# One product of 256 columns for a context tile's high part, and the addition of two half sums

## Chip, cores and metric

The kernel runs on one core of a Trainium2 chip. The metric is the device time of one execution in microseconds; the time before is 469.51 us, the median of 3 runs (467.02 to 473.10).

## Reference

Three blocks follow one another on 4 batches of 128 tokens with 128 features, each with a residual sum: cross attention with 16 heads over a context of 2048 rows with one null key, an attention with squared scores, and a layer of experts. The change lies in the cross attention, and of that in the weighted sum over the context:

```python
sim = jnp.einsum('bhid,bhjd->bhij', q * scale, k)
attn = jax.nn.softmax(sim, axis=-1)
out = jnp.einsum('bhij,bhjd->bhid', attn, v)
out = out.transpose(0, 2, 1, 3).reshape(b, n, h * d)
out = out @ Wo
return _ln(out, lno_s, lno_b)
```

Everything is float32.

## The kernel before, in words

The matrices of keys and values are folded into the query side and the output side, so that each head works on the normalised context itself: scores are products of a folded query with the context, and the softmax averages the context's rows; a 128x129 matrix of the head (`wvo`) then makes the head's contribution to the output. There are 64 heads (4 batches of 16); a head is one pair of batch and head, with 128 queries and 2048 context rows (16 tiles of 128 rows).

To be exact enough with float16 products, each float32 operand is split into a high and a low float16 part. `c_of(b, 0)` and `c_of(b, 1)` are the high and the low part of a batch's context, parts 2 and 3 the same transposed. The exponentials are split in the same way into `ph` and `pl`, and the DMA transposes both into `pT[:, slot, 0]` (high) and `pT[:, slot, 1]` (low), with three slots for consecutive heads. Three products are kept of the four: high by high, low context by high exponentials, high context by low exponentials.

All five engines follow orders written out by hand, with semaphores between them. The main loop runs over the heads i = 0 to 63. In round i each engine does this:

- TensorE (L1439 on): scores of head i in two halves of 1024 context rows, six products of 512 columns each (`scores`, L1366), as soon as the exponentials have freed a region of PSUM; the output product of head i - 4 (`to_output`, L1417), which waits for VectorE's copy; then the weighted sum of head i - 3: `average_hi` (L1397) waits for the transposed high exponentials and makes 32 products, `average_lo` (L1410) waits for the transposed low exponentials and makes 16. All 48 add up in the columns 0 to 127 of the head's PSUM bank, 6 or 7 in turn. Ahead of the scores some rounds have a further product or 8 transposes of context tiles (`turn_tiles`, L1353).
- VectorE (L1110 on): maxima of the scores of head i (`head_max`, L878: two reductions of 128x1024 and a small minimum), the addition of head i - 4 into the output (`add_head`, L902: denominator, reciprocal, a fused multiply and add), some other work of the round (`between`, L1045), and the copy of the weighted sum of head i - 3 from PSUM into `osb` (`sum_out`, L895; the copy is L900). `step` gives an instruction a count and `settle` waits for it.
- ScalarE (L622 on): exponentials of head i from PSUM (L520) and their high parts (L529), and some other work.
- GpSimd (L416 on): low parts of the exponentials by subtraction (`low_parts`, L357; L365), which wait for the high parts and for the transfer that read the same buffer two heads ago, and some other work.
- SyncE (L308 on): the two DMA transposes of head i (L284, L288) and, in some rounds, a load of expert weights.

After the loop TensorE mixes the last heads' sums with the scores of the second attention (L1603 to L1632), and VectorE's order there is written out as well (L1153 to L1165). The output product writes the columns 128 to 256 of the head's bank.

Of the kernel before, what the change touches and what calls it, by code (L numbers as in the profile page):

```python
# [21 lines left out]
ALU = mybir.AluOpType  # L22
# [6 lines left out]
P = 128  # L29
B = 4  # L30
NCTX = 2048
JT = NCTX // P
NT = B * JT
H, DH = 16, 64
# [27 lines left out]
def build(nc, x, ctx_in, mask, Wq, Wkv, Wo, w1, w2, vectors, spread, squares, rope, out):  # L62
    with ExitStack() as ctx:
        def sb(name, shape, dt=F32):
            return ctx.enter_context(nc.sbuf_tensor(name, shape, dt))
# [3 lines left out]
        def S(name):  # L69
            if name not in sems:  # L70
                sems[name] = ctx.enter_context(nc.semaphore(name))
            return sems[name]
# [11 lines left out]
        pT = ring[:, :].bitcast(F16).rearrange("p (s w t q) -> p s w t q", s=3, w=2, t=JT)  # L84
        absorb = sb("absorb", [P, H, P])
        wvo = sb("wvo", [P, H, P + 1])
        xnT = sb("xnT", [P, W])
        osb = sb("osb", [P, 2, P])
        y3 = sb("y3", [P, B, P])

        def c_of(b, which):
            return cs[:, b % 3, which]
# [74 lines left out]
        ps = ctx.enter_context(nc.psum_tensor("ps", [P, 8, 512], F32))  # L167
# [43 lines left out]
        def by_parity(banks):  # L211
            return banks.rearrange("p (o j n) -> p o j n", o=2, n=P)
# [4 lines left out]
        def o_bank(h):  # L217
            return 6 + h % 2
# [35 lines left out]
        T, V, A, G = nc.tensor, nc.vector, nc.scalar, nc.gpsimd  # L254
# [439 lines left out]
        def _(dve):  # L694
            n = [0]

            def step(ins):

                n[0] += 1
                ins.then_inc(S("dve_step"), 1)  # L700

            def settle():
                dve.wait_ge(S("dve_step"), n[0])
# [191 lines left out]
            def sum_out(h):  # L895

                dve.wait_ge(S("o_mm"), h + 1)
                if h >= 2:
                    dve.wait_ge(S("zh_mm"), h - 1)
                V.tensor_copy(osb[:, h % 2, :], ps[:, o_bank(h), 0:P]).then_inc(S("o_out"), 1)  # L900

            def add_head(h):  # L902

                b, zh = h // H, ps[:, o_bank(h), P:2 * P + 1]
                dve.wait_ge(S("pnull"), h // 4 + 1)
                dve.wait_ge(S("zh_mm"), h + 1)
                step(V.tensor_scalar(den[:, h:h + 1], zh[:, P:P + 1], pnull[:, h:h + 1], None, op0=ALU.add))  # L907
                settle()
                step(V.reciprocal(rden[:, h:h + 1], den[:, h:h + 1]))  # L909
                settle()  # L910
                if h:
                    dve.wait_ge(S("y_acc"), h)
                else:
                    dve.wait_ge(S("c0_ready"), 1)
                V.scalar_tensor_tensor(out=y3[:, b, :], in0=zh[:, 0:P], scalar=rden[:, h:h + 1],  # L915
                                       in1=y3[:, b, :] if h % H else c0[:, :], op0=ALU.mult,
                                       op1=ALU.add).then_inc(S("y_acc"), 1)
# [192 lines left out]
            for i in range(NHEADS):  # L1110
# [16 lines left out]
                if i >= 4:  # L1127
                    add_head(i - 4)
# [19 lines left out]
                if i >= 3:  # L1148
                    sum_out(i - 3)
# [3 lines left out]
            parts_out(0)  # L1153
            parts_out(1)
            add_head(60)
            sum_out(61)
            rope_sum(1)
            add_head(61)
            rope_high(1)
            rope_low(1, 0)  # L1160
            rope_low(1, 1)
            sum_out(62)
            add_head(62)
            sum_out(63)
# [3 lines left out]
            last, first = slice(3, 4), slice(0, 3)  # L1168
# [105 lines left out]
        def _(pe):  # L1274
            def mm(o, a, b_, start=True, stop=True, **k):
                return T.matmul(o, a, b_, start=start, stop=stop, **k)  # L1276
# [5 lines left out]
            for t in range(HT):  # L1282
                last = T.transpose(PAIR4[:, t * P:(t + 1) * P], wq[:, t * P:(t + 1) * P], ident[:, :])
            last.then_inc(S("wqT_mm"), 1)
            for b in range(B):
                pe.wait_ge(S("xn_ready"), b + 1)
                last = T.transpose(ps[:, 6, b * P:(b + 1) * P], xn[:, b, :], ident[:, :])
# [4 lines left out]
            for t in range(HT):  # L1292
                last = mm(SC[0][:, t * P:(t + 1) * P], wkv[:, t * P:(t + 1) * P], lmat[:, :])
# [5 lines left out]
            for odd in range(2):  # L1299
                r = slice(odd * DH, (odd + 1) * DH)  # L1300
                for h in range(odd, H, 2):
                    last = mm(by_parity(psf[:, 2048:4096])[:, odd, h // 2, :], wqT[r, h // 2, :], wkT[r, h // 2, :])
# [36 lines left out]
            for b in range(B):  # L1339

                last = mm(ps[:, 0, b * H:(b + 1) * H], xnT[:, b * P:(b + 1) * P], nullm[:, :])
# [55 lines left out]
            def average_hi(h):  # L1397

                b, s = h // H, h % 3
                out_ = ps[:, o_bank(h), 0:P]  # L1400
                if h % H == 0:
                    pe.wait_ge(S("c_den"), b + 1)
                if h >= 2:
                    pe.wait_ge(S("y_acc"), h - 1)
                pe.wait_ge(S(f"phT{h % 2}"), 16 * (h // 2 + 1))
                for t in range(JT):
                    mm(out_, c_of(b, 0)[:, t, :], pT[:, s, 0, t, :], start=t == 0, stop=False)
                    mm(out_, c_of(b, 1)[:, t, :], pT[:, s, 0, t, :], start=False, stop=False)

            def average_lo(h):  # L1410
                b, s = h // H, h % 3
                pe.wait_ge(S(f"plT{h % 2}"), 16 * (h // 2 + 1))
                for t in range(JT):
                    last = mm(ps[:, o_bank(h), 0:P], c_of(b, 0)[:, t, :], pT[:, s, 1, t, :], start=False, stop=t == JT - 1)
                last.then_inc(S("o_mm"), 1)

            def to_output(h):  # L1417
                pe.wait_ge(S("o_out"), h + 1)
                mm(ps[:, o_bank(h), P:2 * P + 1], osb[:, h % 2, :], wvo[:, h % H, :]).then_inc(S("zh_mm"), 1)

            def tokens_T(g, bank):
                for k, b in enumerate(batches(g)):
# [16 lines left out]
            for i in range(NHEADS):  # L1439
# [23 lines left out]
                if i >= 4:  # L1463
                    to_output(i - 4)
# [5 lines left out]
                elif i == 1:  # L1470
# [3 lines left out]
                    for k in range(4):  # L1474
                        last = T.transpose(ps[:, 5, k * P:(k + 1) * P], aw_in[:, k, :], ident[:, :])
# [8 lines left out]
                else:  # L1484
# [17 lines left out]
                    elif i == 60:  # L1502
                        pe.wait_ge(S("qkv_ready"), 2)
                    average_hi(i - 3)
                    average_lo(i - 3)
                    if i == 3:
                        pe.wait_ge(S("ql_ready"), 6)
# [99 lines left out]
            parts_T(0)  # L1607
            parts_T(1)
            to_output(60)
            average_hi(61)  # L1610
            pe.wait_ge(S("p32_ready"), UNITS)
            scores2(0)
            scores2(1)
            pe.wait_ge(S("stT1"), 1)
            scores2(2)
            average_lo(61)
            to_output(61)
            average_hi(62)
            scores2(3)
            average_lo(62)  # L1620
            to_output(62)
            pe.wait_ge(S("st_lo"), 4)
# [101 lines left out]
```

## Time and profile before

| | |
|---|---|
| median of the runs | 469.51 us (467.02 to 473.10) |
| profiled execution | 469.47 us |
| its span | 467.7 us, mean granted TensorE clock 0.960 |
| busy | TensorE 431.0, VectorE 400.2, ScalarE 341.3, GpSimd 324.1 us |
| the main loop | from about 57 to 430 us |

Times in the timeline are microseconds from the start of the span. PE is TensorE, PEld its loads of weights, DVE VectorE, ACT ScalarE, POOL GpSimd, SP SyncE. A matmul's row in the timeline includes the run through the array, so the spacing of starts tells the rate and the duration does not. All products that go through the helper `mm` have the line L1276; the names tell them apart: `ps<-ring,cs` are the products of the weighted sums, `ps<-cs,qh` and `ps<-cs,ql` the scores, `ps<-wvo,osb` the output products. "Idle before" is the time in which an engine stood, with what ended it. An instruction's busy time contains time in which it has begun and can't go on.

### The profile page before, as it was taken

Reading aid. Unit: us, or ns where it says so; the run is one execution under the profiler, and the core shown is the slowest. Engines: PE = TensorE matmul, PEld = TensorE weight load, DVE = VectorE, ACT = ScalarE, POOL = GpSimd, SP = SyncE. Lnnn points to the kernel's source line nnn. Section 1 sums busy time; section 2 is a strip of 40 time slices with the busy share of each in tenths; the row PEclk is TensorE's granted clock in tenths of the full one; section 3 lists DMA queues with packets and bytes.
Section 4 is the critical chain, followed back from the end, with each engine's and each line's share of the span. In section 5 each row is a group of like instructions: output and inputs, shape, how many; then the busy total and the mean of one; then the engine's idle time right before and its main releaser. Section 6 shows DMA issues by size and latency. Waiting matters only on the chain.

```text
span 467.7 us, 11767 instructions
## 1 busy us (share of the span) xinstructions
PE 431.0 (92%) x4719; PEld 322.4 (69%) x4719; DVE 400.2 (86%) x841; ACT 341.3 (73%) x431; POOL 324.1 (69%) x193
## 2 busy tenths in 40 slices
PE   3888989999999999999999999999999979998574
PEld 3755557667777777777777777777777767777454
DVE  5649889988998999999999999999899999875753
ACT  2446845888777698987877998889777977895332
POOL 1133638676777897777779987778988999885210
PEclk9769999999999999999999999999999999999767
DMA  8904787999999999999999999999999999994000
GB/s 267 365 2 90 148 168 136 185 183 170 170 178 186 192 177 197 179 193 195 203 189 193 202 207 200 198 207 210 203 198 201 201 182 170 193 193 60 1 1 24
DMA packets 276750, 79.71 MB, mean 170 GB/s; under 512 B 267431, under 2 KB 274392, under 8 KB 276312
## 3 DMA queue, kind: packets, MB, share of 16 engines
q1 hardware_dynamic: 274696, 76.87, 90.8%
q10 hardware_dynamic: 2000, 2.10, 1.4%
q8 instruction: 37, 0.61, 0.5%
q14 instruction: 17, 0.14, 0.1%
HBM read 11.58 MB, written 0.26 MB: 25 GB/s over the span
## 4 chain that ended last, share of the span: by engine, by line
PE 67%; DVE 21%; DMA 6%; issue 3%; ACT 1%; POOL 1%; ACTq 0%; DVEq 0%
PE ps L1276 65%; DVE mx L882 6%; DMA ring<-pl 5%; DVE cs L860 2%; DMA cs<-in_Wkv 2%; DVE absorb L732 1%; PE ps L1362 1%; POOL pl L365 1%; DVE pnull L893 1%; PE ps L1311 1%; DVE den L907 1%; DVE y L915 1%; DVE osb L900 1%; DVE absorb L924 1%; DVE rden L909 1%
## 5 line engine op out<-in xcount | busy, mean ns | idle before, releaser
L365 POOL TENSOR_TENSOR pl<-pw,ph 128x1024 f16<-128x1024 f32 x128 | 271.0, 2138 | 87.0 <-ACT ph L529 61.8
L520 ACT ACTIVATE pw<-ps,negm 128x1024 f32<-128x1024 f32 x128 | 135.5, 1110 | 71.8 <-DVE negm L886 71.7
L1276 PE MATMUL ps<-ring,cs 128*128 128x128 f16 x3072 | 182.7, 219 | 0.3 <-DMA ring<-pl 0.3
L1276 PEld LDWEIGHTS ps<-ring,cs 128*128 128x128 f16 x3072 | 176.9, 98 | 2.3 <-issue 0.6
L882 DVE TENSOR_REDUCE mx<-ps 128x1 f32<-128x1024 f32 x128 | 153.6, 1219 | 14.1 <-PE ps L1276 11.7
L1276 PE MATMUL ps<-cs,qh 128*128 128x512 f16 x512 | 144.1, 383 | 4.0 <-ACT pw L520 1.7
L529 ACT ACTIVATE ph<-pw 128x1024 f16<-128x1024 f32 x128 | 128.0, 1054 | 2.8 <-DMA ring<-ph 2.8
L1276 PEld LDWEIGHTS ps<-cs,qh 128*128 128x128 f16 x512 | 48.1, 99 | 55.9 <-issue 10.1
L1276 PE MATMUL ps<-cs,ql 128*128 128x512 f16 x256 | 77.4, 384 | 0.0
L1276 PEld LDWEIGHTS ps<-cs,ql 128*128 128x128 f16 x256 | 25.3, 99 | 31.0 <-issue 1.4
L1276 PEld LDWEIGHTS ps<-wvo,osb 128*128 128x128 f32 x128 | 23.4, 190 | 16.1 <-DVE osb L900 8.4
L1276 PE MATMUL ps<-wvo,osb 128*128 128x129 f32 x128 | 25.8, 283 | 4.7 <-DVE osb L900 4.6
L900 DVE COPY osb<-ps 128x128 f32<-128x128 f32 x64 | 18.0, 281 | 7.5 <-PE ps L1276 6.4
L915 DVE SCALAR_TENSOR_TENSOR y<-ps,rden,y 128x128 f32<-128x128 f32 x60 | 21.1, 351 | 2.1
L860 DVE TENSOR_TENSOR cs<-cx,cs 128x508 f16<-128x508 f32 x12 | 20.1, 1679 | 0.0
L542 ACT ACTIVATE cx<-cx,ln_col 128x128 f32<-128x128 f32 x48 | 20.1, 485 | 0.0
L1276 PE MATMUL ps<-xnT,absorb 128*128 128x512 f32 x32 | 17.7, 645 | 2.2 <-DVE ql L808 2.0
L886 DVE TENSOR_SCALAR negm<-mx,nneg 128x1 f32<-128x1 f32 x64 | 17.5, 273 | 2.3
L893 DVE TENSOR_TENSOR pnull<-negm,nneg 128x4 f32<-128x4 f32 x16 | 18.5, 1155 | 0.0
L907 DVE TENSOR_SCALAR den<-ps,pnull 128x1 f32<-128x1 f32 x64 | 13.4, 209 | 1.5 <-PE ps L1276 1.3
L806 DVE TENSOR_SCALAR qh<-ps,qbias 128x512 f16<-128x512 f32 x13 | 9.7, 747 | 4.1 <-PE ps L1276 4.1
L345 POOL TENSOR_SCALAR cx<-cx,mv,rmask 128x128 f32<-128x128 f32 x2 | 1.8, 915 | 16.1 <-DVEq L788 16.1
(212 smaller groups left out, 398.1 us busy)
## 6 DMA issues: line engine op xcount, KB each, us to landing
cx<-in_ctx SPq DMA_DIRECT2D x3, 1024.0 KB, 12.9
cx<-in_w SPq DMA_DIRECT2D x8, 256.0 KB, 3.2
cs<-in_w SPq DMA_DIRECT2D x8, 256.0 KB, 3.8
cx<-in_ctx SPq DMA_DIRECT2D x2, 512.0 KB, 7.4
cs<-in_Wkv ACTq DMA_DIRECT2D x2, 512.0 KB, 9.1
ring<-ph SPq DMA_TRANSPOSE x64, 4.8
ring<-pl SPq DMA_TRANSPOSE x64, 4.9
cs<-in_Wo ACTq DMA_DIRECT2D x1, 512.0 KB, 13.0
```

The source lines that it names most:

```text
L365: G.tensor_tensor(pl[:, i % 2, keys], pw[:, unit % 4, :], ph[:, i % 2, keys], ALU.subtract).then_inc(S("pl_ready"), 1)
L520: A.activation(pw[:, unit % 4, :], region(unit), ACT.Exp, bias=negm[:, i:i + 1]).then_inc(S("p32_ready"), 1)
L529: A.activation(ph[:, i % 2, half * UK:(half + 1) * UK], pw[:, unit % 4, :], ACT.Copy).then_inc(S("ph_ready"), 1)
L542: last = A.activation(cx[:, at, :], cx[:, at, :], ACT.Identity, bias=ln_col[:, b, 1, t:t + 1], scale=ln_col[:, b, 0, t:t + 1])
L860: V.tensor_tensor(c_of(b, 1)[:, t0:t0 + 4, 1:P], cx[:, b * JT + t0:b * JT + t0 + 4, 1:P], c_of(b, 0)[:, t0:t0 + 4, 1:P], ALU.subtract).the ...
L882: V.tensor_reduce(mx[:, i % 2, half:half + 1], region(unit), op=ALU.max, axis=AX_X, negate=True).then_inc(S("dve_step"), 1)
L886: V.tensor_scalar(negm[:, i:i + 1], mx[:, i % 2, 0:1], mx[:, i % 2, 1:2], nneg[:, i:i + 1], op0=ALU.min, op1=ALU.min).then_inc(S("m_ready" ...
L893: V.tensor_tensor(pnull[:, heads], negm[:, heads], nneg[:, heads], ALU.subtract).then_inc(S("null_arg"), 1)
L900: V.tensor_copy(osb[:, h % 2, :], ps[:, o_bank(h), 0:P]).then_inc(S("o_out"), 1)
L907: step(V.tensor_scalar(den[:, h:h + 1], zh[:, P:P + 1], pnull[:, h:h + 1], None, op0=ALU.add))
L915: V.scalar_tensor_tensor(out=y3[:, b, :], in0=zh[:, 0:P], scalar=rden[:, h:h + 1], in1=y3[:, b, :] if h % H else c0[:, :], op0=ALU.mult, o ...
L1276: return T.matmul(o, a, b_, start=start, stop=stop, **k)
```

## The change

The high part of a context tile meets both kinds of exponentials in one product of 256 columns: the left 128 columns of the bank get the sum over the high exponentials by the high context, the right 128 columns the sum over the low exponentials by the high context. The low context by the high exponentials goes to the right half too. Tile 0 of the high context is left as two products of 128 columns, since the first opens the bank. A head has 33 products, then, 18 of 128 columns and 15 of 256, and 17 of them come ahead of the wait for the low exponentials. VectorE copies the left half into `osb` and then adds the right half. The output product writes the columns 256 to 384.

```diff
@@ sum_out(h)
-                V.tensor_copy(osb[:, h % 2, :], ps[:, o_bank(h), 0:P]).then_inc(S("o_out"), 1)
+                step(V.tensor_copy(osb[:, h % 2, :], ps[:, o_bank(h), 0:P]))
+                settle()
+                V.tensor_tensor(osb[:, h % 2, :], osb[:, h % 2, :], ps[:, o_bank(h), P:2 * P], ALU.add).then_inc(S("o_out"), 1)
@@ add_head(h)
-                b, zh = h // H, ps[:, o_bank(h), P:2 * P + 1]
+                b, zh = h // H, ps[:, o_bank(h), 2 * P:3 * P + 1]
@@ average_hi(h)
+                mm(out_, c_of(b, 0)[:, 0, :], pT[:, s, 0, 0, :], start=True, stop=False)
                 for t in range(JT):
-                    mm(out_, c_of(b, 0)[:, t, :], pT[:, s, 0, t, :], start=t == 0, stop=False)
-                    mm(out_, c_of(b, 1)[:, t, :], pT[:, s, 0, t, :], start=False, stop=False)
+                    mm(ps[:, o_bank(h), P:2 * P], c_of(b, 1)[:, t, :], pT[:, s, 0, t, :], start=False, stop=False)
@@ average_lo(h)
-                for t in range(JT):
-                    last = mm(ps[:, o_bank(h), 0:P], c_of(b, 0)[:, t, :], pT[:, s, 1, t, :], start=False, stop=t == JT - 1)
+                mm(ps[:, o_bank(h), P:2 * P], c_of(b, 0)[:, 0, :], pT[:, s, 1, 0, :], start=False, stop=False)
+                for t in range(1, JT):
+
+                    last = mm(ps[:, o_bank(h), 0:2 * P].rearrange("p (w q) -> p w q", w=2), c_of(b, 0)[:, t, :],
+                              pT[:, s, :, t, :], start=False, stop=t == JT - 1)
@@ to_output(h)
-                mm(ps[:, o_bank(h), P:2 * P + 1], osb[:, h % 2, :], wvo[:, h % H, :]).then_inc(S("zh_mm"), 1)
+                mm(ps[:, o_bank(h), 2 * P:3 * P + 1], osb[:, h % 2, :], wvo[:, h % H, :]).then_inc(S("zh_mm"), 1)
```

## Rows read from the trace of the kernel before

**Rows 1.** The page: busy time by engine, and the chain by engine.

```profile
PE 431.0 (92%) x4719; PEld 322.4 (69%) x4719; DVE 400.2 (86%) x841; ACT 341.3 (73%) x431; POOL 324.1 (69%) x193
...
PE 67%; DVE 21%; DMA 6%; issue 3%; ACT 1%; POOL 1%; ACTq 0%; DVEq 0%
```

**Rows 2.** Timeline, one head on TensorE: start us, us, engine, line, operation, names, shapes, count.

```profile
150.93 0.39 PE L1276 MATMUL ps<-wvo,osb 128*128 128x129 f32 x2
...
151.15 2.84 PE L1276 MATMUL ps<-ring,cs 128*128 128x128 f16 x48
...
153.83 0.59 PE L1276 MATMUL ps<-cs,qh 128*128 128x512 f16 x2
...
156.42 0.39 PE L1276 MATMUL ps<-wvo,osb 128*128 128x129 f32 x2
```

**Rows 3.** Timeline of VectorE; then L915: ns min/median/max, first and last start.

```profile
163.58 0.21 DVE L907 TENSOR_SCALAR den<-ps,pnull 128x1 f32<-128x1 f32 x1
163.82 0.16 DVE L909 RECIPROCAL rden<-den 128x1 f32<-128x1 f32 x1
...
211.00 0.28 DVE L900 COPY osb<-ps 128x128 f32<-128x128 f32 x1
211.20 0.68 DVE L867 COPY cs<-ps 128x1024 f16<-128x1024 f16 x1
...
435.37 0.28 DVE L978 TENSOR_TENSOR ql<-ps,rowb 128x128 f32<-128x128 f32 x1
...
L915 DVE SCALAR_TENSOR_TENSOR y<-ps,rden,y x60: 349/350/354, 74.4 to 429.5; 128x128 f32<-128x128 f32 x60
```

**Rows 4.** Waits of VectorE, 57 to 161 us: total us, times, longest.

```profile
DVE qh L806 <- PE ps L1276: 4.1, 8, 0.8
DVE mx L882 <- PE ps L1276: 3.1, 8, 0.6
```

**Rows 5.** Waits of VectorE, 161 to 360 us, then 360 to 415 us.

```profile
DVE mx L882 <- PE ps L1276: 3.0, 7, 1.0
...
DVE mx L882 <- PE ps L1276: 2.3, 4, 1.0
```

**Rows 6.** Timeline of GpSimd and VectorE; group of L860, 161 to 360 us; L860 overall.

```profile
161.68 4.22 POOL L365 TENSOR_TENSOR pl<-pw,ph 128x1024 f16<-128x1024 f32 x2
...
164.29 1.63 DVE L849 TENSOR_TENSOR ln_col<-ln_col,mcol 128x8 f32<-128x8 f32 x1
...
L860 DVE TENSOR_TENSOR cs<-cx,cs 128x508 f16<-128x508 f32 x8 | 15.6, 1951 | 0.0
...
L860 DVE TENSOR_TENSOR cs<-cx,cs x12: 667/1640/2640, 100.8 to 307.7; 128x508 f16<-128x508 f32 x12
```

**Rows 7.** Waits of GpSimd, 161 to 217 us, then 217 to 360 us.

```profile
POOL pl L365 <- ACT ph L529: 7.3, 6, 1.7
...
POOL pl L365 <- DMA ring<-pl: 21.4, 14, 2.7
```

**Rows 8.** The chain (start us, us), then the timeline of TensorE, 236 to 245 us.

```profile
236.87 6.23 DMA ring<-pl
...
240.88 1.95 PE L1276 MATMUL ps<-ring,cs 128*128 128x128 f16 x32
...
243.14 1.07 PE L1276 MATMUL ps<-ring,cs 128*128 128x128 f16 x16 [0.31 <-DMA ring<-pl]
```

**Rows 9.** Who waited for L900; waits of TensorE's loads, 415 to 430 us; timeline there.

```profile
  PEld ps L1276: 8.4, 11
...
PEld ps L1276 <- DVE osb L900: 2.4, 4, 0.9
...
424.78 1.95 PE L1276 MATMUL ps<-ring,cs 128*128 128x128 f16 x32
...
424.98 1.02 ACT L666 ACTIVATE ql<-ps 128x1024 f16<-128x1024 f16 x1 [1.42 <-PE ps L1516]
```

## The prediction

> **What bounds the kernel now.** I read the page first: TensorE is busy 92% of the span, VectorE 86%, and the chain that ended last lies on TensorE for 67% and on VectorE for 21% [rows 1]. So two engines have to be followed. In the timeline of TensorE the reader is to look at one plain head: the 48 products of a head start at 151.15, the 12 score products at 153.83 and the next output product at 156.42 us [rows 2]. The 48 products thus take 153.83 - 151.15 = 2.68 us, 55.8 ns each, the 12 score products 2.59 us, 216 ns each, and a head 156.42 - 150.93 = 5.49 us with no hole. By 512 columns in 216 ns, a column costs at most 0.42 ns, and 128 columns 54 ns: of each product about 2 to 2.5 ns is not columns.
>
> Next the waits of VectorE, by stretch. From 57 to 161 us (heads 0 to 16) it waits for TensorE in every head, 4.1 + 3.1 = 7.2 us in 16 waits [rows 4]. From 161 to 360 us (34 heads) it waits only 3.0 us, and from 360 to 415 (9 heads) 2.3 us [rows 5]. So in the second half VectorE has no idle time of its own, while 11 times in the whole trace TensorE stood for the copy of L900 [rows 9].
>
> But its busy time there isn't all work. The 128x8 multiplication of L849 at 164.29 took 1.63 us and ended at 165.92; GpSimd's two subtractions ran from 161.68 to 165.90 [rows 6]. The same form on 128x508 elements takes 0.67 us at its shortest, 1.95 us on the mean of 8 in this stretch [rows 6]. An instruction of VectorE whose inputs both lie in SBUF stands until the running GpSimd instruction has ended. These 8 alone hold 8 x (1.95 - 0.67) = 10.2 us of such standing.
>
> **The change, part by part.** TensorE: a head goes from 48 products of 128 columns to 18 of 128 and 15 of 256. The columns are 6144 as before, so what goes is 15 products' fixed part: 15 x 2.5 ns = 0.037 us a head. Bounds: nothing, if a product over two pieces of 128 columns runs a little worse than one over a single piece; and all that isn't columns, 2.68 - 6144 x 0.42 ns = 2.68 - 2.59 = 0.09 us a head. I take 0.037.
>
> VectorE: a head gets one more instruction, an addition of 128x128 from PSUM and SBUF into SBUF, behind a wait for the copy. The nearest row is the addition of this form and size at 435.37, 0.28 us [rows 3]. The wait costs what the reciprocal's costs behind the denominator: 163.58 + 0.21 = 163.79 against a start at 163.82, 0.03 us. Copy and next instruction start 0.20 us apart today (211.00 and 211.20). After the change the addition starts 0.28 + 0.03 = 0.31 us after the copy, and what follows it 0.20 us later: +0.31 us a head, for VectorE and for the output product that waits. The addition has one input in PSUM; the fused form of L915, which has that too, lasts 349 to 354 ns in 60 instances [rows 3], so it doesn't stand for GpSimd. Bounds for the step: 0.20 us (no more than an issue), and 0.35 + 0.03 = 0.38 us (the fused form's length). Queued behind it are the next head's maxima, then the exponentials of ScalarE.
>
> The order of the products: today 32 products come ahead of the wait for the low exponentials, 32 x 55.8 ns = 1.79 us; then 17 do, 0.95 us. The wait is reached 0.84 us earlier and 1.73 us of work, not 0.89, lie behind it. Before, only one head stood there: the transfer issued at 236.87 landed at 243.10, while the 32 products had begun at 240.88 [rows 8]. There the wait grows by up to 0.84 us; elsewhere the transfer mostly lands earlier.
>
> **The sum, by stretch.** It stands against the profiled execution, 469.47 us, of which 467.7 are the span; the median of the runs shown is 469.51, so the two can be read as one.
>
> Heads 0 to 16: 17 x 0.31 = 5.3 us lie in the 7.2 us that VectorE waits. TensorE sets the pace and gains 17 x 0.037: -0.6 us.
>
> 161 to 217 us (10 heads): no waits to speak of, but nearly every head has an instruction that stands for GpSimd. In this stretch GpSimd waits for ScalarE [rows 7], and so follows VectorE's maxima of the head before. What VectorE loses in one head is taken up by the shorter standing; what the head before lost is not. The lateness grows in every second head: 10 / 2 x 0.31 = 1.6 us.
>
> 217 to 360 us (24 heads): here GpSimd starts 14 times when a transfer of the low exponentials has landed, 21.4 us of waiting [rows 7]. The end for which VectorE stands is then set by transfers and not by VectorE, and a later copy costs standing, not time: 0. If that cover is gone, 24 x 0.31 = 7.4 us less the waits. The longer wait for low exponentials falls into lateness that is there already: +0.1 us.
>
> 360 to 415 us (9 heads): 2.8 us against 2.3 us of waits and more standing: +0.4 us.
>
> The last four heads (415 to 430 us): TensorE waits for the copy in each of them [rows 9], so 4 x 0.31 = 1.2 us show in full. Also, the last head's products ahead of the wait begin at 424.78 and would end 0.84 us earlier than today, at about 425.8; the scores behind them need the copy of L666, which ends at 424.98 + 1.02 = 426.00. TensorE stands for those 0.2 us, and the longer rest comes behind it: +0.2, less 4 x 0.037. Together +1.3 us.
>
> Sum: -0.6 + 1.6 + 0 + 0.1 + 0.4 + 1.3 = +2.8 us, 469.5 + 2.8 = **472.3 us**.
>
> **The rivals.** *The standing covers nothing* (slower). If GpSimd always follows VectorE, by way of maxima, exponentials and high parts, its end moves as VectorE's does, and each 0.31 us from 161 us on is carried in full: 34 x 0.31 - 3.0 = 7.5 us to 360 us, 9 x 0.31 - 2.3 = 0.5 to 415, and with the ends +1.3 and -0.6 that is +8.7 us, 478.2. With a step of 0.38 us it is (34 + 9 + 4) x 0.07 = 3.3 more, 481.5. It decides from the point where VectorE's lateness passes the 14 waits of GpSimd for transfers. For it: VectorE has no idle time there [rows 5]. Against it: those 14 waits [rows 7].
>
> *TensorE gains what isn't columns* (faster). With 0.09 us a head in 60 heads, and VectorE's addition hidden but in the last four: -5.4 + 1.3 = -4.1 us, 465.4. For it: 15 of a head's 48 weight loads go with their products. Against it: products of 512 columns show the same fixed part as those of 128 [rows 2], and from 161 us on VectorE gives no room for it.
> The Trainium skill (TensorE: Matmul & The Clock Gate, Back-to-back issue gap) states more: in a stream of pairs of load and product the spacing is set by both, about 81 ns at 128 columns and 131 ns at 512. By it the change would save an estimated 48 x 81 - (18 x 81 + 15 x 98) = 960 ns a head on TensorE (98 ns lies between its two figures for 256 columns). The measured 55.8 and 216 ns [rows 2] contradict both figures, the first from below and the second from above, so the row decides.
>
> *The half sums aren't what is paid for, the order is*: each head from 217 to 360 us stands for its low exponentials. Price: at most once 0.84 us and a part again wherever the transfers catch up, some 3 us for 24 heads, 475.5. For it: transfers take up to 6.2 us there. Against it: one wait in 64 heads [rows 8], and a later TensorE leaves them more time.
>
> **How the numbers follow.** The forecast, 472.3, with its own range 469 to 475.5, has 0.50; the full carry 0.25, about half of it beyond 2%; TensorE's gain 0.13, a quarter of it beyond 2%; the order 0.12. Two per cent, 9.4 us, is about what a measurement of this kernel can tell from no change. Slower by more than that: 0.5 x 0.25 and a little from the others, 0.15; faster by more: 0.03; within: 0.82. The range leaves out the upper part of the full carry and the lower part of TensorE's gain, about one in ten each: 467 to 480.
>
> **What would show it.** Right steps show as follows: products of 256 columns start 109 ns apart (up to 114 would cancel the gain); the new addition lasts 0.28 us in all 64 heads; VectorE's waits for TensorE before 161 us fall from 7.2 to about 2 us; the mean of L860's instructions falls below 1.95 us, as the standing takes up lateness; the waits of GpSimd for transfers from 217 to 360 us shrink, and the last four heads take 1.3 us longer. The forecast is wrong if L860's mean stays as it is and the maxima come 0.3 us later with each head after 161 us (then the full carry holds), or if heads from 161 us on are shorter than 5.49 us.

## The result, and the profile after

The changed kernel takes 466.39 us in the median (462.24 to 471.63, 20 runs) against 469.09 us (464.92 to 473.1, 20 runs) of the kernel before: ratio 0.9949, 95% interval 0.9926 to 0.9972. In two later comparisons on other occasions the same file gave 0.9938 (0.9902 to 0.9974) and 0.9979 (0.9943 to 1.0015). So it is a small gain, some 0.2 to 0.6%; the last of the three intervals takes in no change. Executions over 1.5% above a kernel's fastest are left out of the ratios, so a ratio can differ from that of the two medians. The forecast was a small loss, 472.3 us, and 466.39 lies 0.6 us under the lower end of its range. The profiled execution took 468.66 us with a span of 466.8 (before: 469.47 and 467.7).

The page of the kernel after, busy time and chain, answers to [rows 1]:

```profile
PE 428.4 (92%) x3759; PEld 307.3 (66%) x3759; DVE 402.7 (86%) x905; ACT 340.2 (73%) x431; POOL 323.7 (69%) x193
...
PE 67%; DVE 26%; issue 3%; DMA 2%; ACT 1%; ACTq 0%; DVEq 0%
```

Here is the first surprise to see: 64 additions of 0.287 us are 18.4 us, yet VectorE's busy time rose by only 402.7 - 400.2 = 2.5 us. Some 16 us of what was counted as busy before were not work.

One head in TensorE's timeline (start us, us), to set beside [rows 2]:

```profile
151.59 0.39 PE L1278 MATMUL ps<-wvo,osb 128*128 128x129 f32 x2
151.82 2.81 PE L1278 MATMUL ps<-ring,cs 128*128 128x128 f16 x33
154.46 0.59 PE L1278 MATMUL ps<-cs,qh 128*128 128x512 f16 x2
...
157.05 0.39 PE L1278 MATMUL ps<-wvo,osb 128*128 128x129 f32 x2
```

The 33 products take 154.46 - 151.82 = 2.64 us where 48 took 2.68, and the head 157.05 - 151.59 = 5.46 us where it took 5.49. The addition in VectorE's timeline, and its group with who waited for it, to set beside [rows 3] and [rows 9]:

```profile
212.33 0.28 DVE L900 COPY osb<-ps 128x128 f32<-128x128 f32 x1
212.64 0.29 DVE L902 TENSOR_TENSOR osb<-osb,ps 128x128 f32<-128x128 f32 x1
212.85 0.68 DVE L867 COPY cs<-ps 128x1024 f16<-128x1024 f16 x1
```

```profile
L902 DVE TENSOR_TENSOR osb<-osb,ps x64: 286/286/289, 62.3 to 427.8; 128x128 f32<-128x128 f32 x64
...
  PEld ps L1278: 10.1, 12
  PE ps L1278: 5.8, 7
```

The addition starts 0.31 us after the copy and the next instruction 0.21 us after that. VectorE's waits (total us, times, longest), first 57 to 161 us, then 161 to 360 and 360 to 415 us, against [rows 4] and [rows 5]:

```profile
DVE qh L806 <- PE ps L1278: 2.0, 4, 1.2
DVE mx L882 <- PE ps L1278: 1.5, 3, 0.7
...
DVE mx L882 <- PE ps L1278: 3.0, 6, 0.9
...
DVE mx L882 <- PE ps L1278: 1.4, 2, 0.7
```

The 7.2 us of the first stretch went to 3.5. From 161 to 360 us the waits did not shrink at all: 3.0 us both times, although 34 x 0.31 = 10.5 us of work came in. It came out of the standing for GpSimd, as the group of L860 shows (161 to 360 us; count, total and mean ns, against [rows 6]):

```profile
L860 DVE TENSOR_TENSOR cs<-cx,cs 128x508 f16<-128x508 f32 x8 | 12.4, 1550 | 0.0
```

1951 ns became 1550. Over the whole span I took, for each instruction of VectorE without an input in PSUM, its duration less the shortest duration of its operation and shape: 76 us before, 62 us after. Some 8 us of either sum are no standing: the 64 instances of L886 take 0.27 us each, where another line of that shape takes 0.15. GpSimd's waits, first 161 to 217 us and then 217 to 360 us, against [rows 7]:

```profile
POOL pl L365 <- ACT ph L529: 10.8, 8, 2.2
...
POOL pl L365 <- ACT ph L529: 18.5, 15, 2.5
POOL pl L365 <- DMA ring<-pl: 2.6, 5, 0.8
```

So the waits for transfers, 21.4 us in 14 waits before, are nearly gone, and waits for ScalarE stand in their place: GpSimd now mostly follows VectorE and ScalarE. TensorE at head 31, where [rows 8] show its only wait for low exponentials, runs through:

```profile
241.09 0.39 PE L1278 MATMUL ps<-wvo,osb 128*128 128x129 f32 x2
241.32 2.81 PE L1278 MATMUL ps<-ring,cs 128*128 128x128 f16 x33
243.96 0.59 PE L1278 MATMUL ps<-cs,qh 128*128 128x512 f16 x2
```

Last, the output products of heads 59 to 63 (in brackets what TensorE stood for), against [rows 9], and ahead of them the first and the last of these five in the kernel before:

```profile
410.95 0.39 PE L1276 MATMUL ps<-wvo,osb 128*128 128x129 f32 x2
...
428.45 0.49 PE L1276 MATMUL ps<-wvo,osb 128*128 128x129 f32 x2
```

```profile
408.91 0.39 PE L1278 MATMUL ps<-wvo,osb 128*128 128x129 f32 x2
...
414.40 0.49 PE L1278 MATMUL ps<-wvo,osb 128*128 128x129 f32 x2 [1.58 <-DVE osb L902]
...
418.90 0.49 PE L1278 MATMUL ps<-wvo,osb 128*128 128x129 f32 x2 [0.71 <-DVE osb L902]
...
423.18 0.49 PE L1278 MATMUL ps<-wvo,osb 128*128 128x129 f32 x2 [0.71 <-DVE osb L902]
...
428.13 0.49 PE L1278 MATMUL ps<-wvo,osb 128*128 128x129 f32 x2 [0.38 <-DVE osb L902]
```

From head 59 to head 63 these are 428.13 - 408.91 = 19.22 us, against 428.45 - 410.95 = 17.50 us before: the end costs 1.7 us.

**Where the time went, by stretch.** A trace of this kernel has a mark in each head, the start of its output product. The change of the time between two marks against the profile of before is the price of the stretch. The table gives it in us, for the kernel after and for experiments that are told below. The columns: the forecast; the kernel after, in its first, second and third profile; the kernel before, profiled again; the new products without the addition; the addition without the new products; the new order alone.

| heads (us) | forecast | after | after, second | after, third | before, again | products only | addition only | order only |
|---|---|---|---|---|---|---|---|---|
| 0 to 16 (66-162) | -0.6 | -0.89 | -0.88 | -0.87 | 0.00 | -0.97 | 0.00 | 0.00 |
| 16 to 26 (162-218) | +1.6 | -0.01 | +0.01 | +0.01 | -0.08 | -0.46 | +0.35 | -0.08 |
| 26 to 50 (218-357) | +0.1 | -1.42 | -1.61 | -1.49 | 0.00 | -0.68 | -0.87 | +0.35 |
| 50 to 59 (357-411) | +0.4 | -1.21 | +0.92 | -1.42 | -0.44 | -1.62 | +0.29 | +0.59 |
| 59 to 63 (411-428) | +1.3 | +1.72 | +1.49 | +1.71 | +0.45 | +0.29 | +1.49 | +0.23 |
| sum | +2.8 | -1.81 | -0.07 | -2.06 | -0.07 | -3.44 | +1.26 | +1.08 |

The column of the kernel before, again, says how far to trust a cell: up to 218 us within 0.1 us; to 357 us it came back within 0.01 at this mark but was up to 0.3 off between; from there on some 0.5 us at these marks and up to 1.2 between. This is the better case. In 357 to 411 us the second profile of the kernel after lies 2.1 us above the first, and in 218 to 357 us two experiments that run the same instructions up to head 59 (the reduction, alone and with the last heads in the old form) came out 1.6 us apart. So single cells of a few tenths are sure up to 218 us alone. The start of the loop is left out of the table: head 0 begins anywhere from 0.5 us earlier to 2.6 us later among these profiles, for a reason that is none of the change (the last section).

### The profile page after: what moved, and what is told of

Read it like the earlier page. It is cut to its first block, busy times and chain, and to the rows that moved or that the text cites. A ratio compares the mean times of both kernels' runs of the same rounds, so it can differ in the third digit from the quotient of the medians.

```text
span 466.8 us, 9911 instructions
## 1 busy us (share of the span) xinstructions
PE 428.4 (92%) x3759; PEld 307.3 (66%) x3759; DVE 402.7 (86%) x905; ACT 340.2 (73%) x431; POOL 323.7 (69%) x193
## 4 chain that ended last, share of the span: by engine, by line
PE 67%; DVE 26%; issue 3%; DMA 2%; ACT 1%; ACTq 0%; DVEq 0%
PE ps L1278 64%; DVE mx L882 9%; DVE pnull L893 2%; DMA cs<-in_Wkv 2%; DVE ln_col L849 1%; PE ps L1364 1%; DVE osb L902 1%; DVE osb L900 1%; DVE y L917 1%; DVE den L909 1%; DVE absorb L732 1%; PE ps L1313 1%; DVE rden L911 1%; DVE ql L1003 1%; DVE absorb L932 1%
## 5 line engine op out<-in xcount | busy, mean ns | idle before, releaser
L1278 PE MATMUL ps<-ring,cs 128*128 128x128 f16 (+1 forms) x2112 | 180.1, 243 | 0.0
L1278 PEld LDWEIGHTS ps<-ring,cs 128*128 128x128 f16 x2112 | 158.2, 98 | 11.1 <-issue 0.6
L1278 PEld LDWEIGHTS ps<-cs,qh 128*128 128x128 f16 x512 | 49.9, 99 | 57.4 <-issue 11.3
L1278 PEld LDWEIGHTS ps<-wvo,osb 128*128 128x128 f32 x128 | 23.4, 190 | 17.6 <-DVE osb L902 10.1
L900 DVE COPY osb<-ps 128x128 f32<-128x128 f32 x64 | 18.1, 282 | 7.6 <-PE ps L1278 6.3
L902 DVE TENSOR_TENSOR osb<-osb,ps 128x128 f32<-128x128 f32 x64 | 18.4, 287 | 2.2
L893 DVE TENSOR_TENSOR pnull<-negm,nneg 128x4 f32<-128x4 f32 x16 | 19.5, 1216 | 0.0
L886 DVE TENSOR_SCALAR negm<-mx,nneg 128x1 f32<-128x1 f32 x64 | 17.5, 273 | 2.3
L860 DVE TENSOR_TENSOR cs<-cx,cs 128x508 f16<-128x508 f32 x12 | 16.8, 1396 | 0.0
```

Of the source, the lines that this page charges most:

```text
L886: V.tensor_scalar(negm[:, i:i + 1], mx[:, i % 2, 0:1], mx[:, i % 2, 1:2], nneg[:, i:i + 1], op0=ALU.min, op1=ALU.min).then_inc(S("m_ready" ...
L893: V.tensor_tensor(pnull[:, heads], negm[:, heads], nneg[:, heads], ALU.subtract).then_inc(S("null_arg"), 1)
L900: step(V.tensor_copy(osb[:, h % 2, :], ps[:, o_bank(h), 0:P]))
L902: V.tensor_tensor(osb[:, h % 2, :], osb[:, h % 2, :], ps[:, o_bank(h), P:2 * P], ALU.add).then_inc(S("o_out"), 1)
```

## The experiments

Three theories were put against each other. A: the fixed part of the products is gained in every head, and the addition is paid for only in a few places and at the end (ahead of the first experiments A had the end alone; the single step told next was added after them). B: the new order of the products, and transfers that come earlier by it, made the difference. C: from 161 us on each addition is carried in full. Diffs are against the kernel after unless something else is said.

**The addition alone.** The 48 products of the kernel before, the low ones into the right half, then copy and addition.

```diff
-                mm(out_, c_of(b, 0)[:, 0, :], pT[:, s, 0, 0, :], start=True, stop=False)
                 for t in range(JT):
+                    mm(out_, c_of(b, 0)[:, t, :], pT[:, s, 0, t, :], start=t == 0, stop=False)
                     mm(right, c_of(b, 1)[:, t, :], pT[:, s, 0, t, :], start=False, stop=False)
...
+                for t in range(JT):
+                    last = mm(right, c_of(b, 0)[:, t, :], pT[:, s, 1, t, :], start=False, stop=t == JT - 1)
```

> The 48 products of 128 columns and their order are those of before; only the second half sum and VectorE's addition are there. Theory A (TensorE's fixed part of a product is what was gained, 0.037 us a head, and the addition costs only in the last four heads): no gain, +1 to +2.5 us on before, 470 to 471.5 us where before is 469.1; heads between 161 and 360 us still 5.49 us where TensorE sets the pace. Theory B (the order of the products or earlier transfers made the gain): also no gain, so this run alone doesn't tell A from B. Theory C (the addition is carried in full from 161 us on): +8 us, 477.

Measured: 469.58 us, ratio to the kernel before 1.0017 (0.9980 to 1.0053). By the times alone that is no difference, and theory C's 8 us is excluded; the marks' +1.26 us lies within A's range. The trace says more, since up to head 20 it stands on the trace of before to 0.03 us: twenty heads with 0.31 us more on VectorE each, and nothing on TensorE. Then there is one step of 0.32 us, at head 21, and nothing more up to head 30. It can be seen in two timelines. The kernel before:

```profile
178.46 4.22 POOL L365 TENSOR_TENSOR pl<-pw,ph 128x1024 f16<-128x1024 f32 x2 [1.87 <-DMA ring<-pl]
...
180.75 1.95 DVE L893 TENSOR_TENSOR pnull<-negm,nneg 128x4 f32<-128x4 f32 x1
...
186.44 0.35 DVE L915 SCALAR_TENSOR_TENSOR y<-ps,rden,y 128x128 f32<-128x128 f32 x1
186.73 1.40 DVE L860 TENSOR_TENSOR cs<-cx,cs 128x508 f16<-128x508 f32 x1
...
188.05 0.28 DVE L900 COPY osb<-ps 128x128 f32<-128x128 f32 x1
...
186.85 0.62 PE L1362 MATMUL ps<-ident,cs 128*128 128x128 f16 x8
```

and the kernel with the addition alone:

```profile
178.48 4.22 POOL L365 TENSOR_TENSOR pl<-pw,ph 128x1024 f16<-128x1024 f32 x2 [1.80 <-DMA ring<-pl]
...
181.20 1.52 DVE L893 TENSOR_TENSOR pnull<-negm,nneg 128x4 f32<-128x4 f32 x1
...
186.79 0.35 DVE L917 SCALAR_TENSOR_TENSOR y<-ps,rden,y 128x128 f32<-128x128 f32 x1
187.08 1.26 DVE L860 TENSOR_TENSOR cs<-cx,cs 128x508 f16<-128x508 f32 x1
...
188.26 0.28 DVE L900 COPY osb<-ps 128x128 f32<-128x128 f32 x1
...
187.20 0.62 PE L1364 MATMUL ps<-ident,cs 128*128 128x128 f16 x8
```

VectorE reaches the subtraction at 180.75 later by 0.45 us, and it lasts 1.52 instead of 1.95: the two end at 182.70 and 182.72, 0.02 us after GpSimd's (178.46 + 4.22 = 182.68, and 182.70). The lateness is gone, as GpSimd itself had started when a transfer landed, and not later than before. One addition later (at 183.57) the sum y ends at 187.14 instead of 186.79. The transposes of TensorE wait for that bank, and had started 0.06 us behind it: no reserve, so they move by 0.35. L860 then takes up 0.14 of it. Behind this step TensorE itself is 0.35 us later, and the later heads have that as reserve. The Trainium skill (SBUF — State Buffer, Who interferes with whom) says it as a rule: an instruction of VectorE with two inputs in SBUF contends with a GpSimd instruction that reads SBUF, for ports that are an exclusive lock. The trace agrees, by the two ends above; what I had not drawn from it is that the end of such a standing belongs to GpSimd and, where GpSimd's start has not moved, wipes out the lateness of VectorE up to its length.

**The products alone.** VectorE only copies the left half.

```diff
-                step(V.tensor_copy(osb[:, h % 2, :], ps[:, o_bank(h), 0:P]))
-                settle()
-                V.tensor_tensor(osb[:, h % 2, :], osb[:, h % 2, :], ps[:, o_bank(h), P:2 * P], ALU.add).then_inc(S("o_out"), 1)
+                V.tensor_copy(osb[:, h % 2, :], ps[:, o_bank(h), 0:P]).then_inc(S("o_out"), 1)
```

> The products are those of after; VectorE copies the left half alone, so the right half sum is left out of the output. Theory A: the gain of TensorE shows without the cost of the last heads, 64 x 0.037 = 2.4 us below before and about 1.3 us below after: 465 to 466.5 us. Theory C: some 8 us below after.

Measured: 465.92 us, ratio 0.9984 (0.9952 to 1.0016): by itself not told from no change, but the trace shows the gain head by head, -0.97 us to head 16 and -0.46 in the next ten (10 x 0.037 = 0.37, and the wait of 0.08 us that the transposes at 186.85 had is gone too). The gain goes on behind 161 us, where the forecast had stopped counting it. In 218 to 357 us it had reached -2.35 us at head 47; then TensorE stood once for a transfer (waits of TensorE, total, times, longest):

```profile
PE ps L1276 <- DMA ring<-pl: 1.8, 1, 1.8
```

So where VectorE is quicker, the transfers are what comes next, and part of what it could give goes into waiting for them.

**The order alone.** 48 products into one half, in the order of the kernel after, no addition.

```diff
                 for t in range(1, JT):
-                    last = mm(ps[:, o_bank(h), 0:2 * P].rearrange("p (w q) -> p w q", w=2), c_of(b, 0)[:, t, :],
-                              pT[:, s, :, t, :], start=False, stop=t == JT - 1)
+                    mm(out_, c_of(b, 0)[:, t, :], pT[:, s, 0, t, :], start=False, stop=False)
+                    last = mm(out_, c_of(b, 0)[:, t, :], pT[:, s, 1, t, :], start=False, stop=t == JT - 1)
```

> 48 products of 128 columns into one half, no addition, but in the order of after: 17 ahead of the wait for the low exponentials, 31 behind it. Theory A: within 0.5 us of before. Theory B: 2 to 3 us below before, with GpSimd's waits for transfers as short as in after (2.6 us, where before has 25.2).

Measured: 468.51 us, ratio 1.0010 (0.9979 to 1.0042). In the trace nothing moves up to head 20, and the wait at head 31 is gone, 0.48 us; later it loses more than that: 2.2 us at head 40, where TensorE stood 2.17 us for VectorE's copy, and 1.2 at head 54, where its granted clock had fallen (the last section), so that the sum of +1.08 is not the price of the order. GpSimd's waits for transfers from 217 to 360 us fell to 6.9 us, and no gain came with that. Theory B falls as the cause of the gain.

**The last four heads in the old form.**

```diff
+                if h >= LAST:
+                    V.tensor_copy(osb[:, h % 2, :], ps[:, o_bank(h), 0:P]).then_inc(S("o_out"), 1)
+                    return
```

(LAST is 60; their 48 products are those of the kernel before, too.)

> After, but the heads 60 to 63 have the 48 products, their order and the single copy of before. Theory A: the cost of the last heads goes, 1.2 to 1.7 us below after. Theory B and C: as after within 0.5 us.

Measured: 465.97 us, ratio 0.9981 (0.9949 to 1.0013). In the trace heads 59 to 63 take 0.31 us more than before instead of 1.72, and up to head 59 it goes as the kernel after does (-0.89, -0.01, -1.67 and -1.39 in the rows of the table). So 1.4 us of the addition's price sits in the last four heads; in the times, 466.39 and 465.97 came from different comparisons and don't show it.

**The kernel after, again**, and one reduction in its place, two copies and four.

> The changed kernel unaltered, for a second profile and a comparison with the kernel before and with the others of this batch on one chip. Theory A (the products' fixed part is gained, 0.037 us a head, and the addition costs only a single step in 161-217 us and the last four heads): ratio to the kernel before 0.993 to 0.999. GpSimd's waits for transfers, 25.2 us in the profile of before and 2.6 us in that of after: if they are an effect of the change, under 6 us here; if they differ from run to run, anything from 1 to 25 us. Theory C (the addition carried in full from 161 us): 1.015 and more.

Measured: 466.18 us against 468.00, ratio 0.9938 (0.9902 to 0.9974), which bears out A and excludes C. GpSimd's waits for transfers came to 7.3 us, not under 6. In its profile the marks stay within 0.2 us of those of the first up to head 52; then 2.1 us are lost at heads 53 and 54, and with them nearly the whole gain of that execution. Most of the loss is TensorE's granted clock (the last section).

```diff
-                step(V.tensor_copy(osb[:, h % 2, :], ps[:, o_bank(h), 0:P]))
-                settle()
-                V.tensor_tensor(osb[:, h % 2, :], osb[:, h % 2, :], ps[:, o_bank(h), P:2 * P], ALU.add).then_inc(S("o_out"), 1)
+                V.tensor_reduce(osb[:, h % 2, :], ps[:, o_bank(h), 0:2 * P].rearrange("p (w q) -> p q w", w=2), op=ALU.add, axis=AX_X).then_inc(S("o_out"), 1)
```

> Copy and addition become one reduction over the two halves: one instruction of 0.41 us (a reduction of 256 elements took 408 ns in the profile) in place of 282 + 30 + 287 ns, 0.19 us less a head. Theory A (VectorE decides only at a single step of some 0.35 us in 161-217 us and in the last four heads): 4 x 0.19 + 0.2 = about 1 us faster than the changed kernel, ratio to the kernel before 0.990 to 0.997. Theory C (VectorE decides from 161 us on): 47 x 0.19 = 8.9 us faster, ratio 0.975.

Measured: 465.12 us, ratio 0.9941 (0.9905 to 0.9976): 1.1 us below the kernel after by the medians and not told from it by the ratios, as A says, not 9 us faster. Its group, and the output products of heads 59 and 63:

```profile
L900 DVE TENSOR_REDUCE osb<-ps 128x128 f32<-128x256 f32 x64 | 26.6, 415 | 7.1 <-PE ps L1276 5.9 <-DVE mv L715 0.9
...
406.68 0.39 PE L1276 MATMUL ps<-wvo,osb 128*128 128x129 f32 x2
...
424.96 0.49 PE L1276 MATMUL ps<-wvo,osb 128*128 128x129 f32 x2 [0.19 <-DVE osb L900]
```

One instruction of 415 ns does what took 0.6 us. The last four heads take 18.28 us, 0.9 less than with copy and addition, and the step at head 21 is gone (-0.06 there).

Now the other way: VectorE's copy twice, then four times, to find where the cover ends.

```diff
                 step(V.tensor_copy(osb[:, h % 2, :], ps[:, o_bank(h), 0:P]))
                 settle()
+                step(V.tensor_copy(osb[:, h % 2, :], ps[:, o_bank(h), 0:P]))
+                settle()
```

> The copy of the left half is done twice, so VectorE has 0.31 us a head (20 us in all) more than in the changed kernel. Theory A (lateness is taken out of VectorE's standing for GpSimd, of which 48 us are left between 161 and 415 us): heads 0 to 16 hold it (VectorE busy 85.4 of 91 us in 70-161 us, 16 x 0.31 = 5.0 us more), then +0.5 in 161-217 us, +1 to +2 in 217-415 us, +1.3 in the last heads: 2.5 to 4 us more than the changed kernel, standing down by some 14 us to 47 us. Theory C (cover used up by the first addition, from here on each is carried): 47 x 0.31 = 14.6 us more.

Measured: 475.14 us, ratio 1.0135 (1.0089 to 1.0182), 9.0 us above the kernel after of the same comparison. That is between the theories, 2.5 to 4 by A and 14.6 by C.

> The copy of the left half is done four times: 0.93 us a head (59.5 us in all) more on VectorE than in the changed kernel. Theory A: VectorE becomes the bound everywhere: heads 0 to 16 +9 us (14.9 us more against the 5.6 us that VectorE is not busy there), 161-415 us 43 x 0.93 = 40 us less the greater part of the 48 us of standing, so +5 to +25 us, last heads +4: 18 to 38 us more than the changed kernel, and GpSimd's waits no longer come from transfers at all. If the standing covers nothing: 47 x 0.93 + 9 = 53 us more.

Measured: 500.52 us, ratio 1.0589 (1.0521 to 1.0657), 34 us above the kernel after, within A's 18 to 38. The prices of the five stretches of the table are -0.04, +1.66, +0.49, -0.13 and +4.75 us with two copies, and +6.99, +4.36, +9.32, +1.93 and +5.79 with four. (With two copies, 2.15 of the 4.75 us lie between heads 60 and 61, against 0.29 in the kernel after; there TensorE's granted clock was 0.50 from 417.71 to 421.13 us.) Of the 59.5 us that three more copies add, 34 are paid. TensorE's waits for the addition with two copies, with four, and what GpSimd waits for with four:

```profile
PE ps L1280 <- DVE osb L904: 9.1, 10, 2.1
```

```profile
PE ps L1284 <- DVE osb L908: 20.0, 21, 2.7
...
POOL pl L365 <- ACT ph L529: 108.2, 55, 9.1
```

The standing falls as VectorE's work grows: 76 us before, 62 with the addition, 55 with a second copy, 42 with four. The cover is a stock that is drawn down, and each further 0.31 us a head is paid for more dearly: the first some 1.6 us by the marks (-1.81 against -3.44 with the products only), the second 9 and the next two together 25 by the medians. With the second copy A's terms were too small: against the kernel after it cost 0.9 us up to 162 us (expected: nothing), 1.7 to 218 (0.5) and 3.0 to 411 (1 to 2). At the end it cost 3.0 (1.3), but 1.9 of that lie in the one head with the lower clock, so for the end it is not shown.

**The kernel before, again.**

> The kernel before unaltered, for a second profile. Theory A (earlier transfer landings and fewer GpSimd waits for transfers are mostly an effect of VectorE's added time, with run variation): GpSimd's waits for transfers 9 to 25 us as in the kernels without the addition (25.2, 14.7, 9.4), VectorE's standing 67 to 76 us; TensorE's 0.53 us at the low exponentials of head 31 and its 2.7 us at 375 us do not come back at the same heads, as they are due to a late transfer of one run. If they are due to the order of the products before: both come back. Ratio 1 within 0.4%.

Measured: 469.27 us, ratio 1.0008 (0.9972 to 1.0044). GpSimd's waits from 217 to 360 us, in this profile of the kernel before, then in a third one of the kernel after (next experiment), then with the addition alone:

```profile
POOL pl L365 <- DMA ring<-pl: 16.9, 11, 2.9
POOL pl L365 <- ACT ph L529: 6.6, 4, 2.6
```

```profile
POOL pl L365 <- ACT ph L529: 19.4, 16, 2.5
POOL pl L365 <- DMA ring<-pl: 1.5, 3, 0.6
```

```profile
POOL pl L365 <- ACT ph L529: 14.6, 11, 2.3
POOL pl L365 <- DMA ring<-pl: 8.3, 8, 1.9
```

How long GpSimd waits for transfers belongs in the main to the program, though it differs by some 5 us from run to run: 21.4 and 16.9 us before; 2.6, 7.3 and 1.5 in the three profiles after; 8.3 with the addition alone, 6.9 with the order alone, 14.7 with the products alone; 12.6 and 17.6 with the reduction, alone and with the last heads in the old form. The wait at head 31 came back in the kernel before as well and in no other form, against what I expected of a single late transfer; most of the 2.7 us before head 53 did not come back.

**A version with both remedies**: the reduction, and the last four heads in the old form (the two diffs above together).

> One reduction in place of copy and addition, and heads 60 to 63 in the form of the kernel before. Theory A: 0.5 to 1 us for the reduction and 1.3 us for the last heads: 1.5 to 2.5 us faster than the changed kernel, ratio to the kernel before 0.988 to 0.994, and to_output from head 59 to head 63 no later than in the kernel before (+0.3 us at most). Theory C: 10 us faster.

> The changed kernel unaltered, to stand beside the two others on one chip. Ratio to the kernel before 0.992 to 0.998; the step of +0.3 us at head 21 and some +1.5 to +1.8 us from head 59 to head 63 come back in its profile.

Measured: 465.21 us, ratio 0.9935 (0.9902 to 0.9967), and the kernel after beside it 467.20, ratio 0.9979 (0.9943 to 1.0015). The expected 1.5 to 2.5 us are there in the medians, 2.0, but the intervals overlap, so that it beats the kernel after is likely and not shown; that it beats the kernel before is shown. In its trace the last four heads take 0.12 us more than before. But its marks add up to -1.50 us, no more than those of the kernel after: from 218 to 357 us it has +0.97 where the reduction alone has -0.61, with the same instructions up to head 59. Of that, 1.4 us came at heads 32 and 33, where TensorE stood for a transfer and for VectorE's sum; why there in one of the two profiles only was not tried. In the third profile of the kernel after, the step at head 21 (+0.32) and the end (+1.71) came back to 0.01 us.

## Why the prediction was wrong

*What held.* The fixed part of 15 products, 0.037 us a head: 5.49 to 5.46 us. The addition's 0.28 us, its 0.03 us of wait, its 0.31 us of step: 0.286 and 0.31. The end: +1.3 forecast, +1.7 measured, of which the addition is 1.4 to 1.5 (products only +0.29, addition only +1.49). VectorE's waits before 161 us fell, though to 3.5 us and not to 2. L860's mean fell below 1.95 us and GpSimd's waits for transfers shrank, as the last paragraph of the prediction asked. The order's rival, 475.5, fell with the order alone. The rival of the full carry, 478.2 to 481.5, fell with the addition alone, whose five stretches add up to +1.26 us.

*First step that failed: "The lateness grows in every second head: 10 / 2 x 0.31 = 1.6 us."* Measured with the addition alone: +0.35 us, all in one place. I had argued that GpSimd waits for ScalarE in this stretch, follows VectorE's maxima and so hands the lateness on. But two of its eight waits there, 3.2 of 10.5 us, were for transfers, in the trace that I had before me, and one of the two (178.46 us) set the end of the standing that took the lateness away. GpSimd does hand it on in some heads: its first subtraction is 0.67 us later than before at head 27 and 0.95 at head 29. But at heads 28 and 30 it is back at 0.35 and 0.21: the lateness does not add up from head to head. TensorE, once 0.35 us late, has that as reserve in each head that follows.

*Second: the gain of TensorE was counted up to 161 us only.* For 161 to 415 us the forecast had 0, +0.1 and +0.4, since VectorE has no waits there. But an engine without waits that stands inside its instructions doesn't set the pace. TensorE went on setting it, at 5.455 us a plain head: 43 heads x 0.037 = 1.6 us more than I had counted. Head by head this shows up to head 30 (with the products only, 0.34 us from head 21 to head 30); behind it the marks are too uneven to tell 0.037 us a head, and that the gain goes on there is argued from the stretches' sums. The condition that I had named for a wrong forecast, heads shorter than 5.49 us behind 161 us, is what came. Of the rival of TensorE's gain, its price of 0.09 us a head was too high, and its reach over the whole loop was right. The products of 256 columns start 109 to 110 ns apart, and not the 98 that the prediction had estimated from the two figures of the Trainium skill (TensorE: Matmul & The Clock Gate, Back-to-back issue gap).

*Third: the later copy "costs standing, not time: 0" in 217 to 360 us held, but the +0.1 for the stretch was too dear.* It came out at -1.42, -1.61 and -1.49 us in three profiles; 24 x 0.037 = 0.9 us of that is TensorE's gain, the second step. The profile of the addition alone has -0.87, but it is one profile, and two of the same instructions lay 1.6 us apart here; so that the addition makes this stretch shorter is not shown. What its profile shows is 0.5 us less at head 31, where the kernel before waits for a transfer, and another microsecond between marks 38 and 45; against this the addition costs 0.5 to 0.9 us at one more join, at head 34, in the profile of the addition alone and in all three of the kernel after. That the rest of the gain comes by way of the transfers is argued from the waits above, and the order alone shortened those waits without a gain; why the transfer of head 31 lands sooner in every form but that of the kernel before was not tried and stays open.

Put together, the forecast's +2.8 us against -1.8 measured from head 0 to head 63 is 4.6 us: 1.6 in 161 to 217 us, 1.5 in 217 to 360, 1.6 in 360 to 415 (half a microsecond of that is within what the kernel before does by itself, and the second profile of the kernel after, at -0.07 in all, lost 2.1 us here), 0.3 before 161, less 0.4 at the end. The range was too narrow below since it left out "the lower part of TensorE's gain", which I held unlikely because from 161 us on "VectorE gives no room for it".

## What to carry to other kernels

An engine that stands inside its instructions for another engine has a stock of hidden time. Add up its durations above the shortest of each form before you call it the bound: here a busy share of 86% held some 68 us of standing (76 less the 8 of L886). And ask, for each standing, what started the engine that ends it: only if that has not moved does the standing take up lateness. Work added is paid for at the joins that have no reserve, once each, and where the standing ends, at the tail; and the stock is finite, so try twice the work before relying on it.

## What the runs showed that I had not expected

The start of the loop. In the profile of after TensorE ran at half clock for 3.4 us at its beginning. The windows 62 to 64 and 64 to 66 us (length, then busy us of PE, PEld, DVE, ACT and POOL, the granted clock, the DMA share, GB/s):

```profile
62.00:64.00 2.00, 1.90 (x3) 0.60 (x4) 0.73 (x4) 0.00 (x0) 1.95 (x1) 0.59 0.89 172
64.00:66.00 2.00, 2.00 (x6) 0.69 (x5) 1.50 (x2) 0.00 (x0) 0.00 (x0) 0.56 1.13 207
```

In the profile of before the clock is 1.00 in both. Both had let TensorE stand for some 2 us just ahead, 2.07 and 2.00 us. It is not the change: the kernel before, profiled again, has 0.82 and 0.50 in these windows, and in the third profile of the kernel after it is 1.00. The level of 0.5 is 1.2 GHz of 2.4. By this and what lies ahead of it, head 0 began 1.5 us later in the profile of after than in that of before, and 2.0 us later than in the third profile of the same kernel, which is as much as the whole change gives. Comparing two profiles by their spans (-0.9 us) would have hidden the greater part of the gain; comparing them mark by mark did not.

The clock falls inside the loop too, and there the marks do not escape it. In the second profile of the kernel after, at head 53:

```profile
375.84 0.49 PE L1278 MATMUL ps<-wvo,osb 128*128 128x129 f32 x2 [2.27 <-DVE osb L902]
376.17 4.47 PE L1278 MATMUL ps<-ring,cs 128*128 128x128 f16 x33
```

TensorE stood for 2.27 us, and from 376.98 to 380.39 us its granted clock was 0.50. The 33 products took 4.47 us where they take 2.81, so 1.66 us were lost, against a gain of 1.81 and 2.06 us in the first profile and the third. With the order alone the clock was 0.50 from 375.97 to 379.38 us, behind a stand of 2.24 us, and 48 products took 4.15 us instead of 2.84; with two copies it was so from 417.71 to 421.13 us, behind a stand of 2.08 us. But the kernel before stood for 2.75 us at head 53 and kept its clock. So the stand alone doesn't settle it, and what does stays open.

Also, each of the first six heads got 0.09 us shorter instead of 0.037 (the first seven with the products only). Of the difference, 0.05 us lies at the two fp32 query products that follow the last product of a head (0.86 us from their start to the scores instead of 0.91); why wasn't tried.
